# A two-layer block with two mixtures of experts on one Trainium2 core: listed tokens for the last layer's routed experts, and gathered rows as the stationary operand

## The chip, the cores and the metric

One core of one Trainium2 chip (trn2) runs the whole block in one launch. The metric is the device time of that core in microseconds (us). All operands lie in DRAM at the start, and the result must be in DRAM at the end. Engines are named as in the profile: PE is TensorE's matmuls, PEld its weight loads, DVE is VectorE, ACT is ScalarE, POOL is GpSimd, SP is SyncE, which issues most DMAs; a "q" behind a name (PEq, SPq) is the sequencer that feeds the engine.

## The reference

B = 8, S = 256, D = 256, so 2048 tokens, held as 16 tiles of 128. Four residual steps follow each other:

```python
x = x + tanh(g_xattn[0]) * decayed_scan(layernorm(x), ctx, ctx)       # q * scan of k*v, decay 0.9
x = x + tanh(g_ffn[0])   * moe32(layernorm(x))                        # 32 experts, 8 of them per token
x = x + tanh(g_xattn[1]) * windowed_attention(layernorm(x), ctx, ctx) # 16 heads, |i-j| <= 64
x = x + tanh(g_ffn[1])   * switch(layernorm(x))                       # 1 of 2 experts, and a shared one
```

The first mixture, for one token h: the eight chosen experts e have weights w_e, and a shared expert of twice the width is added.

```python
routed = sum_e w_e * (silu(h @ w_gate[e].T) * (h @ w_up[e].T)) @ w_down[e].T   # 256 -> 128 -> 256
shared = silu(h @ sh_gate.T) * (h @ sh_up.T) @ sh_down.T
```

The last layer, with HIDDEN = 1024. A token's row goes to the expert with the larger gate score; to the other expert it goes as a row of zeros, so that expert still adds relu(b1) @ w2 + b2:

```python
one_hot = one_hot(argmax(softmax(xf @ gate_w.T)), 2)
masked  = xf[None] * one_hot.T[:, :, None]
routing = sum_n (relu(masked[n] @ w1[n] + b1[n]) @ w2[n] + b2[n])
shared  = relu(xf @ sw1 + sb1) @ sw2 + sb2
```

## The kernel before

**Arithmetic.** Every matmul operand is split into two 16-bit halves, hi and lo, and a product is three matmuls (`three`, lines 1589 to 1592: hi by hi, hi by lo, lo by hi) into one PSUM group. "A triple" below is one such call. The program is one block for each engine, with the order of the work written out by hand and semaphores between the engines; `since(engine, sem, count)` is a wait for a count.

**Expert tiles (first layer).** Each token's row is listed for its eight experts. The lists are filled up to whole tiles of 128 rows: 160 tiles, worked on as 80 pairs (`TPAIRS`), four pairs to a body (`BODY`), 20 bodies. Body 0 is straight-line code, bodies 1 to 19 are a loop on TensorE (line 1767), with a 12-register load of expert offsets at its head (`offsets`, line 1746). GpSimd gathers the rows of a pair by indirect DMA (line 573). TensorE turns them (`tile_turn`, line 1707, 8 transposes); ScalarE and VectorE evict the turned rows (`tile_turn_hi`, `tile_turn_lo`, lines 753 and 1277). `tile_gate_up` (line 1720) takes a 128x128 block of the expert's weights as the stationary operand, at an address that is a register, and lets the 128 turned rows stream: 8 triples, that is 24 matmuls of 128 columns. The result has hidden units in partitions. ScalarE applies silu, VectorE the product, both split it (`tile_silu`, `tile_gated`, `tile_hidden_hi`, `tile_hidden_lo`), and `tile_down` (line 1736) takes the hidden block as it lies for the stationary operand: 2 triples of 256 columns. ScalarE copies the output to SBUF, SP stores it to `y_rows`. Gate and up run one pair behind the turn, down two behind.

**First eight pairs.** Beside them VectorE works out the slots' weights (`slot_weight`, line 1207), one in each of the first eight steps.

**Attention.** For each of eight batches `attend` (PE line 1994) works through the score groups, values and projections; GpSimd fetches, for the batch three ahead, the eight `y_rows` of each token (`fetch`, line 580), and VectorE adds them to X (`add_rows`, line 1408). X lives in SBUF.

**Last layer.** Tokens go in four chunks of 512. For each chunk there are 24 units: 8 hidden blocks of 128 for each of three sources (`sources`, line 1913: the rows for the shared expert, and the rows masked for expert 0 and for expert 1). A unit is `hidden` (line 1923: 2 triples of 512 columns), ScalarE's relu (`relu_chunk`, line 891), VectorE's two splits (lines 1557 and 1559) and `second` (line 1938: 4 triples of 256 columns into four half banks that add up over the chunk's 24 units). The masks come from `difference` (line 1915), which multiplies the difference of the two gate rows, spread over 128 columns, with the chunk's rows, and from VectorE's `source` (line 1524). At the end of a chunk VectorE adds the four half banks to X (`add_switched`, line 1541), after GpSimd has added the bias row (line 647), and SP stores the chunk to the output (line 440). The rows of later chunks are normalized, turned and split beside the units of the chunk before (`turn_rows`, `turn`, `turn_hi`, `turn_lo`). The loop on every engine is over chunks (TensorE: line 2061).

## Time and profile before

| | |
|---|---|
| median of three runs (lowest to highest) | 1152.07 us (1151.72 to 1153.0) |
| the profiled execution's own time | 1154.46 us |
| its span | 1152.7 us |
| granted TensorE clock, mean | 0.892 |
| busy: PE / PEld | 947.7 us (82%) / 689.2 us (60%) |
| busy: DVE / ACT / POOL | 679.5 us (59%) / 478.6 us (42%) / 439.9 us (38%) |
| moved in HBM | 66.00 MB read, 25.17 MB written |

The span is the profiled execution from its first instruction to its last; its own time is 1.8 us longer, and 2.4 us above the median of the runs. By the slices of the page four stages follow each other: up to some 160 us the scan, the routing and the shared expert; to about 446 us the loop of expert tiles; from about 537 to 888 us the attention; and from 888.3 us to the last product at about 1147.8 us the last layer. A "granted clock" of 1.00 in a row is TensorE's full 2.4 GHz. Bracketed times at the end of a timeline row are idle time before it and what released it.

### The profile page before, as it was taken

What the parts mean: (1) busy time and instruction counts of PE and PEld (TensorE: products, weight loads), DVE (VectorE), ACT (ScalarE), POOL (GpSimd) and SP (SyncE); (2) the same over time, 40 slices, a digit from 0 to 9 for tenths busy, and PEclk for the clock granted to TensorE, in tenths of its full rate; (3) what the DMA queues carried; (4) which work ended last, traced back from release to release, by engine and by line L of the source; (5) the groups of instructions that cost most, each with busy time, mean ns of one, the idle gap of its engine ahead of it and who ended that gap; (6) DMA issues with size and microseconds to landing.
All of it is one profiled execution on the core that took longest, in us unless ns stands there. A gap on an engine that the chain in (4) does not pass through costs nothing.

```text
span 1152.7 us, 23768 instructions
## 1 busy us (share of the span) xinstructions
PE 947.7 (82%) x8314; PEld 689.2 (60%) x8315; DVE 679.5 (59%) x1392; ACT 478.6 (42%) x803; POOL 439.9 (38%) x410
## 2 busy tenths in 40 slices
PE   4365578888888885147998899989988999999998
PEld 3233366777777774115666566666766666666665
DVE  6985877333333334677576856759555655555544
ACT  4668624555455554225343342433543222222221
POOL 4868165555755543784453624521101100000000
PEclk9578579999999997658798987979989999999999
DMA  6355134655454584551211202110000000000000
GB/s 239 92 168 159 53 108 132 225 155 153 139 163 147 150 138 148 190 162 39 70 54 30 74 24 68 46 36 1 11 10 1 1 1 19 1 18 0 19 1 20
DMA packets 48649, 94.05 MB, mean 82 GB/s; under 512 B 7632, under 2 KB 30160, under 8 KB 48464
## 3 DMA queue, kind: packets, MB, share of 16 engines
q1 hardware_dynamic: 34768, 55.52, 14.8%
q0 software_dynamic: 13824, 37.77, 12.7%
q8 instruction: 36, 0.59, 0.2%
q14 instruction: 21, 0.17, 0.0%
HBM read 66.00 MB, written 25.17 MB: 79 GB/s over the span
## 4 chain that ended last, share of the span: by engine, by line
PE 61%; DVE 16%; POOL 9%; issue 8%; ACT 3%; DMA 2%; DVEq 0%; SPq 0%; ACTq 0%; POOLq 0%
PE ps L1590 17%; PE ps L1592 14%; PE ps L1591 14%; POOL HT L586 8%; PE ps L1717 3%; DVE X L1416 3%; PE ps L1881 2%; PE ps L1878 2%; PE ps L1828 1%; DVE nm L1357 1%; PE ps L1825 1%; PE ps L1848 1%; PE ps L1609 1%; PE ps L1858 1%; DVE big L1039 1%
## 5 line engine op out<-in xcount | busy, mean ns | idle before, releaser
L573 POOL DMA_INDIRECT HT<-h_rows,decs x160 | 155.2, 970 | 142.7 <-PE ps L1717 82.8
L586 POOL DMA_INDIRECT HT<-y_rows,slot_of x128 | 135.0, 1054 | 72.1 <-issue 36.0
L1590 PE MATMUL ps<-big,H_hi 128*128 128x256 f16 (+1 forms) x544 | 149.2, 274 | 6.3 <-DVE H_lo L1294 2.8
L1591 PE MATMUL ps<-big,H_hi 128*128 128x256 f16 (+1 forms) x544 | 149.1, 274 | 0.0
L1592 PE MATMUL ps<-big,H_lo 128*128 128x256 f16 (+1 forms) x544 | 148.4, 273 | 0.0
L897 ACT ACTIVATE act_s<-ps,cols 128x512 f32<-128x512 f32 x96 | 65.9, 687 | 176.0 <-PE ps L1592 175.9
L1590 PE MATMUL ps<-stage,big 128*128 128x128 f16 x640 | 134.8, 226 | 3.3 <-issue 2.7
L1592 PE MATMUL ps<-stage,big 128*128 128x128 f16 x640 | 135.4, 227 | 0.0
L1591 PE MATMUL ps<-stage,big 128*128 128x128 f16 x640 | 132.0, 222 | 0.0
L850 ACT ACTIVATE TM<-ps 128x768 f32<-128x768 f32 x64 | 51.9, 810 | 168.8 <-PE ps L1858 168.8
L1557 DVE CAST H_hi<-act_s 128x512 f16<-128x512 f32 x96 | 47.0, 489 | 105.9 <-ACT act_s L897 105.4
L1590 PE MATMUL ps<-big 128*128 128x512 f16 (+2 forms) x224 | 76.2, 340 | 11.0 <-DVE big L1053 11.0
L1357 DVE TENSOR_REDUCE nm<-ps 128x4 f32<-128x768 f32 x64 | 60.9, 952 | 40.2 <-PE ps L1828 40.1
L1288 DVE SCALAR_TENSOR_TENSOR prod<-ps,act_s 128x256 f32<-128x256 f32 x80 | 33.8, 423 | 79.1 <-ACT act_s L763 79.1
L1416 DVE SCALAR_TENSOR_TENSOR X<-HT,weight_of,X 128x256 f32 (+1 forms) x128 | 66.8, 522 | 21.1 <-DMA HT<-y_rows,slot_of 12.3
L1294 DVE TENSOR_TENSOR H_lo<-prod,H_hi 128x256 f16<-128x256 f32 x80 | 35.8, 448 | 71.4 <-ACT H_hi L770 71.4
L1717 PE MATMUL ps<-identh,HT 128*128 128x128 f16 x640 | 49.8, 222 | 32.9 <-issue 31.6
L1591 PE MATMUL ps<-big 128*128 128x512 f16 (+2 forms) x224 | 76.1, 340 | 0.0
L1592 PE MATMUL ps<-big 128*128 128x512 f16 (+2 forms) x224 | 75.9, 339 | 0.0
L1825 PE MATMUL ps<-maskb,identb 128*128 128x384 bf16 x128 | 47.7, 373 | 32.8 <-DVE nm L1357 25.9
L1590 PEld LDWEIGHTS ps<-big,H_hi 128*128 128x128 f16 x544 | 53.1, 98 | 32.8 <-issue 5.8
L1590 PEld LDWEIGHTS ps<-stage,big 128*128 x640 | 62.4, 98 | 15.8 <-issue 4.4
(306 smaller groups left out, 2544.8 us busy)
## 6 DMA issues: line engine op xcount, KB each, us to landing
y_rows<-HT SPq DMA_DIRECT2D x80, 256.0 KB, 2.2
ew_raw<-in_wexp SPq DMA_DIRECT2D x14, 384.0 KB, 3.6
qa<-in_wexp SPq DMA_DIRECT2D x13, 384.0 KB, 3.2
TM<-in_wrest SPq DMA_DIRECT2D x9, 480.0 KB, 3.7
pc_raw<-in_wexp SPq DMA_DIRECT2D x7, 384.0 KB, 3.8
HT<-h_rows,decs POOLq DMA_INDIRECT x160
ew_raw<-in_wrest SPq DMA_DIRECT2D x5, 480.0 KB, 4.0
TM<-in_ctx SPq DMA_DIRECT2D x4, 512.0 KB, 8.7
```

The costliest lines, as they stand in the source:

```text
L573: nc.gpsimd.indirect_dma_start(out=G[:, s % BODY, 2 * D * j:2 * D * j + 2 * D], out_offset=None, in_=h_rows, in_offset=bass.IndirectOffset ...
L586: nc.gpsimd.indirect_dma_start(out=Z[:, (g // 2) * TOP_K + k, :], out_offset=None, in_=y_rows, in_offset=bass.IndirectOffsetOnAxis(ap=slot ...
L850: nc.scalar.activation(PT[:, n % 4, :, :], ps[:, 0:2, 0:2 * SPAN], ACT.Exp).then_inc(exp_done, 1)
L897: nc.scalar.activation(act_s[:, u % 2, :], ps[:, u % 2, :], ACT.Relu, bias=cols[:, C_B1 + u:C_B1 + u + 1], scale=1.0 / WS).then_inc(relu_d ...
L1357: nc.vector.tensor_reduce(o, ps[:, a:a + 2, 0:2 * SPAN].rearrange("p a (g q) -> p a g q", g=2), AX.X, ALU.max, negate=True).then_inc(max_d ...
L1416: nc.vector.scalar_tensor_tensor(xt, Z[:, (g // 2) * TOP_K + k, :], weight_of[:, t, k], xt, ALU.mult, ALU.add).then_inc(z_added, 1)
L1557: nc.vector.tensor_copy(H_hi[:, u % 4, :], act_s[:, u % 2, :]).then_inc(h_hi_done, 1)
L1590: nc.tensor.matmul(o, a_hi, b_hi, start=start, stop=False, **kw)
L1591: nc.tensor.matmul(o, a_hi, b_lo, start=False, stop=False, **kw)
L1592: return nc.tensor.matmul(o, a_lo, b_hi, start=False, stop=stop, **kw)
L1717: last = nc.tensor.transpose(ps16[2 * part + q % 2][:, at:at + P], G[:, q, src:src + P], identh[:, :])
L1825: nc.tensor.matmul(ps[:, bank, 0:2 * SPAN], identb[:, :], maskb[:, qt, :], start=True, stop=False, skip_group_check=True)
```

## The change

It has two parts, and some things that hang on them.

*Expert tiles.* In `tile_gate_up` the operands change places: the 128 gathered and turned rows of a tile are stationary, and the weights stream, 128 columns of gate and 128 of up side by side in one matmul of 256. So there are 4 triples a pair instead of 8. The result now has rows in partitions, and must be turned before the down product: `tile_turn_hidden` (4 transposes), a copy by VectorE (`tile_hidden_turned`), then `tile_down`, which runs three pairs behind the turn instead of two. ScalarE evicts the whole turn (1024 elements, `tile_turned`), and VectorE takes over the copy of the output (`tile_out`). Bodies 0 and 1 are straight-line code, the loop runs over bodies 2 to 19.

*Last layer.* The shared expert keeps its 32 units of 512 tokens. For the routed experts the tokens are listed by expert: those of expert 0 first, those of expert 1 behind them. The list makes eight steps of 256, each for one expert, and a ninth, step 0, for the 256 slots in which the two lists meet, worked on for expert 1 here and for expert 0 in their own step. A row whose expert is the other one in such a step is struck out by the diagonal matrix that turns it (`diagonals`, `turn2`). So there are 9 x 8 units of 256 tokens; the expert of a step is a register that is added to the weights' address (`expert2`, `block_at`). What the unselected expert adds, relu(b1) @ w2, is worked out once for both experts (`floor_rows`, in the first batch of the attention) and added to the bias row, and each routed unit subtracts its own expert's part (`split`). The gates are matmuls of one column (`gates`); ranks and lists come from matmuls and some thirty small operations of VectorE (`ranks2`, `lists2`, `slots2` and others). Rows go to `h2_rows` in DRAM and X, after the shared expert, to `x3_rows`; GpSimd gathers both for a step and scatters the step's result to the output, step 0's to `x3_rows` (`fetch_rows`, `fetch_x`, `store_x`).

The loop over chunks is gone: all 104 units (`LAST`) are straight-line code on every engine. The diff, cut to its core:

```diff
+UB = HIDDEN // P
+SU = 2 * P
+STEPS2 = TOK // SU + 1
+FIRST = NC * UB
+LAST = FIRST + STEPS2 * UB
+ECOLS = UB * 2 * D
...
+        LOW_GATES, HIGH_GATES, RANK, LIST = 6, 10, 12, 19
...
@@ SyncE @@
-            for c in range(NC):
-                sp.wait_ge(y_added, Y_AHEAD + c + 1)
-                sp.dma_start(out[:, CT * c:CT * c + CT, :], X[:, CT * c:CT * c + CT, :]).then_inc(x_out, 16)
+            for n in range(B):
+                if n == B - 2:
+                    sp.wait_ge(y_added, 1)
+                    sp.dma_start(x3_rows[:, 0:CT, :], X[:, 0:CT, :]).then_inc(x3_stored, 16)
+                store_rows2(n)
+            for c in range(1, NC):
+                sp.wait_ge(y_added, c + 1)
+                sp.dma_start(x3_rows[:, CT * c:CT * c + CT, :], X[:, CT * c:CT * c + CT, :]).then_inc(x3_stored, 16)
@@ GpSimd @@
-            inverse_root(6 + B, FFN_EARLY, NT)
...
+            for n in range(B):
+                rows2_lo(n)
+                if n == 1:
+                    routing_constants()
+                if n % 2:
+                    add_bias2(n // 2)
+                if n == B - 3:
+                    inverse_root(6 + B, FFN_EARLY, NT)
+            def fetch_rows(s):
+                if s >= 4:
+                    pool.wait_ge(turns[2].turned, B + s - 3)
+                for h in range(2):
+                    nc.gpsimd.indirect_dma_start(
+                        out=G2[s % 4][:, h, :], out_offset=None, in_=h2_rows,
...
+            def store_x(s):
+                pool.wait_ge(y_added, NC + s + 1)
...
+            for s in range(4):
+                fetch_rows(s)
+            pool.wait_ge(x3_stored, 16 * NC)
+            fetch_x(0)
+            fetch_rows(4)
+            store_x(0)
+            pool.wait_ge(z_moved[0], IN_BASE + 64)
+            for s in range(1, 4):
+                fetch_x(s)
+            for s in range(1, STEPS2):
+                if s + 4 < STEPS2:
+                    fetch_rows(s + 4)
+                store_x(s)
+                if s + 3 < STEPS2:
+                    fetch_x(s + 3)
@@ ScalarE @@
-                nc.scalar.activation(gT[:, q % 2, 0:2 * D], ps16[q % 2], ACT.Copy).then_inc(gt_hi_done, 1)
+                nc.scalar.activation(gT[:, q % 2, :], ps16[q % 2], ACT.Copy).then_inc(gt_done, 1)
...
-                    nc.scalar.activation(Y[:, (q - 2) % BODY, :], ps[:, 4 + q % 2, :], ACT.Copy).then_inc(y_done, 1)
@@ VectorE @@
-                nc.vector.tensor_copy(gT[:, q % 2, 2 * D:4 * D], ps16[2 + q % 2]).then_inc(gt_lo_done, 1)
+            def tile_hidden_turned(s, q):
+                dve.wait_ge(h_turned, s + 1)
+                since(dve, dn_done, s - 1)
+                nc.vector.tensor_copy(HTt[q % 2], ps16[6 + q % 2][:, 0:4 * P]).then_inc(ht_done, 1)
+            def tile_out(s, q, uses):
+                dve.wait_ge(dn_done, s + 1)
+                since(dve, y_stored[q % BODY], 16 * uses)
+                nc.vector.tensor_copy(Y[:, q % BODY, :], ps[:, 4 + q % 2, :]).then_inc(y_done, 1)
             def tile_step(i, q):
-                tile_turn_lo(s, q)
+                if later(i) or q >= 3:
+                    tile_out(s - 3, q - 3, i if q >= 3 else i - 1)
+                if later(i) or q >= 2:
+                    tile_hidden_turned(s - 2, q - 2)
                 if later(i) or q >= 1:
                     tile_gated(s - 1, q - 1)
                     tile_hidden_lo(s - 1, q - 1)
...
+            def add_routed(k):
+                dve.wait_ge(d_done, FIRST + UB * k + UB)
+                dve.wait_ge(z_moved[k % 4], IN_BASE + 64 * (k // 4) + 32)
+                xk = one(X2[:, k % 4, :, :])
+                nc.vector.scalar_tensor_tensor(xk, ps[:, 4 + k % 2, :], tgw[:, 3:4], xk, ALU.mult, ALU.add)\
+                    .then_inc(y_added, 1)
@@ TensorE, expert tiles @@
                 for j in range(2):
-                    for which in range(2):
-                        for k in range(KC):
...
-                            last = three(ps[:, 2 + q % 2, which * 2 * P + j * P:which * 2 * P + j * P + P],
-                                         w_hi, w_lo, g[0], g[1], k == 0, k == KC - 1)
+                    o = ps[:, 2 + q % 2, j * 2 * P:j * 2 * P + 2 * P].rearrange("p (w n) -> p w n", w=2)
+                    for k in range(KC):
...
+                        last = three(o, g[0], g[1], w_hi, w_lo, k == 0, k == KC - 1)
...
+            def tile_turn_hidden(s, q):
+                pe.wait_ge(th_lo_done, s + 1)
+                since(pe, ht_done, s - 1)
+                for part, t in enumerate((H_hi, H_lo)):
+                    for j in range(2):
...
+                        last = nc.tensor.transpose(ps16[6 + q % 2][:, at:at + P], t[:, q % BODY, j * P:j * P + P],
...
             def tile_down(s, q, at):
-                pe.wait_ge(th_lo_done, s + 1)
+                pe.wait_ge(ht_done, s + 1)
...
                     tile_turn(s, q)
+                    if later(i) or q >= 3:
+                        tile_down(s - 3, (q - 3) % BODY, at[2 * q:2 * q + 2])
                     if later(i) or q >= 1:
-                        tile_gate_up(s - 1, (q - 1) % BODY, at[2 * q + 2:2 * q + 4])
+                        tile_gate_up(s - 1, (q - 1) % BODY, at[2 * q + 4:2 * q + 6])
                     if later(i) or q >= 2:
-                        tile_down(s - 2, (q - 2) % BODY, at[2 * q:2 * q + 2])
+                        tile_turn_hidden(s - 2, (q - 2) % BODY)
...
             tile_body(0)
-            with pe.Fori(1, BODIES) as i:
+            tile_body(1)
+            with pe.Fori(2, BODIES) as i:
@@ TensorE, attention and last layer @@
+            def floor_rows():
...
+                for n in range(2 * UB):
...
+                    last = three(ps[:, 4, 0:D], f_hi, f_lo, wr_hi[:, w], wr_lo[:, w], n == 0, n == 2 * UB - 1)
...
+            def hidden(n, at):
...
+                else:
+                    q = (n - FIRST) // UB
+                    pe.wait_ge(turns[2].hi_done, B + q + 1)
+                    pe.wait_ge(turns[2].lo_done, B + q + 1)
+                    for k in range(KC):
+                        last = three(ps[:, n % 2, 0:SU], block_at(n, at, wr_hi, k, P), block_at(n, at, wr_lo, k, P),
+                                     gT2[:, q % 2, k, :], gT2[:, q % 2, KC + k, :], k == 0, k == KC - 1)
...
+                    if u == 0:
+                        pe.wait_ge(y_added, NC + max(k - 1, 0))
+                    tiles, bank = 2, 4 + k % 2
...
+            for n in range(LAST):
+                if n + 2 == FIRST:
+                    at = expert2()
+                if n + 2 < LAST:
+                    hidden(n + 2, at)
...
+                if n == LOW_GATES:
+                    pe.wait_ge(gd_ready, 1)
+                    pe.wait_ge(x_added, B)
+                    pe.wait_ge(turns[2].lo_done, B - 2)
+                    for k in range(B - 2):
+                        gates(k)
+                if n == HIGH_GATES:
+                    pe.wait_ge(turns[2].lo_done, B)
...
+                if n >= FIRST - 4 and (n + 4) % UB == 0 and n + 4 < LAST:
+                    turn2((n + 4 - FIRST) // UB)
+                second(n, at)
```

## Rows read from the trace of the kernel before

**Rows 1.** Stages by window: stretch, length, busy us PE PEld DVE ACT POOL, PEclk, DMA, GB/s.

```profile
160.00:188.00 28.00, 24.21 (x266) 20.21 (x267) 21.13 (x40) 12.27 (x26) 18.71 (x18) 0.88 0.49 148
330.00:385.00 55.00, 48.87 (x608) 41.04 (x608) 19.29 (x48) 28.75 (x65) 30.24 (x32) 1.00 0.51 152
540.00:590.00 50.00, 47.13 (x381) 32.62 (x380) 33.90 (x65) 19.54 (x30) 22.46 (x22) 0.83 0.17 49
950.00:1015.00 65.00, 64.41 (x444) 43.41 (x443) 34.93 (x63) 17.46 (x26) 2.36 (x1) 1.00 0.02 9
```

**Rows 2.** Timeline, TensorE's weight loads of line 1717: start us, length us, [idle <-releaser].

```profile
399.95 0.46 PEld L1717 LDWEIGHTS ps<-identh,HT 128*128 128x128 f16 x8 [1.76 <-issue]
...
403.00 0.54 PEld L1717 LDWEIGHTS ps<-identh,HT 128*128 128x128 f16 x8
...
408.97 0.54 PEld L1717 LDWEIGHTS ps<-identh,HT 128*128 128x128 f16 x8
...
413.75 0.46 PEld L1717 LDWEIGHTS ps<-identh,HT 128*128 128x128 f16 x8 [1.79 <-issue]
```

**Rows 3.** Timeline of TensorE's matmuls, one pair's gate and up.

```profile
403.56 0.22 PE L1590 MATMUL ps<-stage,big 128*128 128x128 f16 x1
...
404.06 0.22 PE L1590 MATMUL ps<-stage,big 128*128 128x128 f16 x1
...
405.07 0.23 PE L1590 MATMUL ps<-stage,big 128*128 128x128 f16 x1
```

**Rows 4.** Register operations at lines 1592 and 1590 between 404.05 and 405.1 us; ns, starts.

```profile
L1592 PEldq FUSED_REGOPS  x5: 46/46/46, 404.1 to 405.1; - x5
L1590 PEldq FUSED_REGOPS  x4: 42/46/46, 404.2 to 405.0; - x4
```

**Rows 5.** Timeline of TensorE's matmuls in the last layer, where halves of a unit begin.

```profile
960.95 0.27 PE L1590 MATMUL ps<-big,H_hi 128*128 128x256 f16 x1
...
962.26 0.38 PE L1590 MATMUL ps<-HT,big 128*128 x1
...
963.56 0.27 PE L1590 MATMUL ps<-big,H_hi 128*128 128x256 f16 x1
```

**Rows 6.** Timeline of VectorE in the same pass of the tile loop.

```profile
400.71 0.42 DVE L1281 COPY stage<-ps 128x512 f16<-128x512 f16 x1 [0.85 <-PE ps L1717]
```

**Rows 7.** Groups by line; busy us, mean ns of one, idle before and its releaser.

```profile
L820 ACT ACTIVATE big<-big 128x1024 f16<-128x1024 f32 x8 | 8.5, 1057 | 0.3
...
L1345 DVE SCALAR_TENSOR_TENSOR prod<-ps,rows 128x512 f32<-128x512 f32 x8 | 5.5, 682 | 0.0
...
L514 POOL TENSOR_TENSOR big<-big 128x512 f16<-128x512 f32 x8 | 11.2, 1417 | 1.8 <-ACT big L719 1.6 <-POOL row_no L546 0.2
...
L586 POOL DMA_INDIRECT HT<-y_rows,slot_of x128 | 135.0, 1054 | 72.1 <-issue 36.0 <-DMA y_rows<-HT 23.5 <-DVE X L1416 12.6
```

**Rows 8.** Waits of TensorE from 540 to 590 us; us in total, times, longest.

```profile
PE ps L1609 <- DVE H_hi L1433: 0.4, 1, 0.4
```

**Rows 9.** Timeline of TensorE's matmuls of the first layer's logits.

```profile
40.79 0.19 PE L1590 MATMUL ps<-gw_hi,HT 128*128 128x32 f16 x1
...
40.95 0.19 PE L1590 MATMUL ps<-gw_hi,HT 128*128 128x32 f16 x1
```

**Rows 10.** Timeline of GpSimd at the start of the last layer.

```profile
902.25 1.12 POOL L458 TENSOR_TENSOR rstd<-veps,halfs 128x4 f32<-128x4 f32 x1 [34.05 <-DVE veps L939]
903.34 2.35 POOL L647 TENSOR_TENSOR X<-X,tgb 128x1024 f32 x1
```

**Rows 11.** Timeline of the end.

```profile
1148.03 1.66 DVE L1547 SCALAR_TENSOR_TENSOR X<-ps,tgw,X 128x256 f32<-128x256 f32 x4 [2.06 <-PE ps L1592]
1149.72 0.33 SPq L440 DMA_DIRECT2D out_x<-X  x1
```

**Rows 12.** Page, part 6: the y rows' gathers, us from issue to landing.

```profile
HT<-y_rows,slot_of POOLq DMA_INDIRECT x128, 2.8
```

**Rows 13.** Line 586 alone: ns min, median and max of one, first and last start.

```profile
L586 POOL DMA_INDIRECT HT<-y_rows,slot_of x128: 942/954/2337, 449.4 to 754.6; - x128
```

More of the change, by code:

```diff
@@ L57 @@
 BODIES = TPAIRS // BODY
-EPAD = 4
+EPAD = 6
 RAWS = 5
@@ L651, in _ @@
+            for n in range(4):
+                pool.wait_ge(z_moved[n], IN_BASE + 64 * ((STEPS2 - 1 - n) // 4 + 1))
         @block.scalar
```

656 lines of the change are left out of this document (453 added, 203 removed).

## The prediction, made before the changed kernel ran

> **What bounds the kernel now.** I read the table of stages first [rows 1]. TensorE is busy 86 to 99% of each of its four stretches, so TensorE's own time is the question, and the stages have different limits.
>
> In the expert tiles of the first layer the chain keeps coming back to TensorE's "issue". One pass of the loop, four pairs of tiles, takes 413.75 - 399.95 = 13.80 us [rows 2]: steps of about 3.0 us between the turns of successive pairs, and at the loop's edge 1.79 us in which TensorE's weight queue waits for nothing that the profile shows. Within a pair the reader is to see two paces [rows 3]: nine 128-column matmuls in 0.50 us (0.056 each), then twelve in 1.01 us (0.084 each). The second pace is that of the register operations [rows 4]: one FUSED_REGOPS at line 1590 and one at 1592 for each triple of matmuls, one such step every 0.25 / 2 = 0.125 us, because the weight's address comes from a register. A pair needs 16 of them for gate and up and 4 for down; with the semaphore and arithmetic steps between them, some 24 x 0.125 = 3.0 us: the pair's time. The columns alone would take less: 24 + 8 matmuls of 128 columns (0.056) and 6 of 256 (0.109, below) = 2.45 us. So TensorE's sequencer bounds this stage.
>
> In the last layer TensorE is busy 64.41 of 65 us at granted clock 1.00 [rows 1], and the columns bound it: a unit's second half (12 matmuls of 256 columns) lasts 962.26 - 960.95 = 1.31 us, its first half (6 of 512) 1.30 [rows 5]. That is 0.109 per 256 columns and 2.61 us a unit, 96 units.
>
> **Expert tiles: what changes.** Gathered rows become the stationary operand, so a gate-and-up triple streams 256 columns (gate and up side by side) and there are 4 triples a pair instead of 8. Register steps fall to 8 + 4 + about 5 = 17, or 2.1 us. Columns become 8 turns + 4 new turns of the hidden rows (12 x 0.056 = 0.67) and 18 matmuls of 256 columns (1.96) = 2.63 us. Columns, not the sequencer, now set the pair.
>
> New on the path: the hidden rows are turned at the end of a pair, copied by VectorE, and used by the down product after the next turn. A copy of that shape starts about 0.3 us after the turn's columns (399.95 + 0.46 to 400.71) and lasts 0.42 [rows 2, 6]: 0.7 us, of which the next turn hides 0.46, so 0.25 us of wait in three pairs of four; the edge hides the fourth. It is nothing if the sequencer's wait comes earlier, 0.7 if the copy queues behind the new eviction of the output on VectorE (0.68 by line 1345, its nearest row [rows 7]). That eviction leaves ScalarE, which gets one of 1024 elements (1.06 by line 820 [rows 7]) for one of 512: both engines have about 2 us of work a pair and stay below 2.9.
>
> The edge (2.0 us of sequencer work with its 12-register load) is today exposed because the sequencer is the slower part. Ahead of a slower array it can run ahead; I take about half as hidden, bounds all and nothing. One pass: 4 x 2.63 + 3 x 0.25 + 1.0 = 12.3 us, 3.07 a pair against 3.45. Over the 72 pairs after the first eight: -27 us; bounds 4 x 2.63 + 3 x 0.7 + 1.8 = 14.4 (+11) and 4 x 2.63 + 0.7 = 11.2 (-47).
>
> The first eight pairs are bound by VectorE, which also works out the slot weights there (21.13 of 28 us [rows 1]); it gets about 0.6 us more in each: +4. The pipeline is one stage deeper at its end: +1. **Sum -22.**
>
> The Trainium skill (TensorE: Matmul & The Clock Gate, Back-to-back issue gap) states that a stream of load and matmul pairs runs at about 81 ns per matmul at 128 columns. That fits the 0.084, and would make it the array's pace rather than the registers'; but the turns, loads and matmuls of 128 columns too, run 8 in 0.46 us, 0.057 each [rows 2], so the trace agrees only where an address is in a register. By that page 12 turns would cost 0.97 instead of 0.67 us a pair, an estimate, and the sum of this part would be near 0.
>
> **Attention.** The floor rows add 48 matmuls of 256 columns to the first batch: 48 x 0.109 = 5.2 us. There TensorE is busy 47.13 of 50 us [rows 1] and waits only 0.4 us for the turned queries, the one wait that could take them in [rows 8], so nothing hides them: **+5** (bounds +2 and, at the half clock that part of this stretch has, +10).
>
> **Last layer.** The shared expert keeps 32 units of 512 tokens, 32 x 2.61 = 83.5 us. The two routed experts take 64 such units today; listed, 9 steps of 256 tokens with 8 units of half the columns: 72 x 12 x 0.109 = 94.2. Saved: 250.6 - 177.7 = 72.9. The gate differences go: 4 x 6 matmuls of 512 columns, 5.2 us; they are replaced by 96 matmuls of one column at 0.027 each (six take 0.16 [rows 9], there with 32 columns): 2.6. Turning the gathered rows costs 9 x 8 x 0.056 = 4.0; ranks and lists about 0.6. Register steps in a routed unit: 8 + 1 = 1.1 us, under its 1.31.
>
> Waits. (a) The low gates stand in front of the seventh unit's second half and wait for a chain: ScalarE's cast of the rows (0.6, half of line 820), GpSimd's low part 1.42, its bias addition 2.35, its root 1.12 [rows 7, 10], then rows and eviction on VectorE (0.7 + 0.7) = 6.9 us. Before, neither the bias addition nor the root stood in front of a matmul. TensorE arrives some 4.5 us after the chain begins (a second half, a turn, two first halves): 2.4 us idle; bounds 0 and 6. (b) Step 0 needs the last shared addition: four operations of 1.66 / 4 [rows 11] after the last product, less one first half: 1.3. (c) Step 0's x rows: after that addition a store (1152.7 - 1149.72 = 3.0 to the end of the span) and two gathers, 1.7 + 3.0 + 1.3 + 2.8 = 8.8 us, under the step's 10.9. Step 1's wait for step 0's scatter and a gather: 2 x (1.3 + 2.8) = 8.2 [rows 7, 12]; hidden too, with some 2 us to spare. If they were late the price is that excess, once, since four buffers then run ahead. (d) At the end one addition (0.8), two scatters (2 x 1.25) and a landing as for a gather (2.8; no scatter is in this trace, so I allow 2 to 6) replace the 4.7 us from 1148.03 to 1152.7 [rows 11, 12]: +1.4. The routing arithmetic on VectorE (some 1.5 us a unit in the worst units) lies in the 1.5 us that its two splits leave of each 2.61; +1 for what doesn't.
>
> Sum: -72.9 - 5.2 + 2.6 + 4.0 + 0.6 + 2.4 + 1.3 + 1.4 + 1 = **-65** (bounds -69 and -54).
>
> **Total.** 1154.46 - 22 + 5 - 65 = 1072.5 for the profiled execution; the median of the runs lies 2.4 below it, so **1070**.
>
> **Rivals.** (A) The tile stage gains nothing: the hop through VectorE, or an edge as exposed as today, gives back what the columns save. For it: the 0.7 us copy on the path and the untouched 2 us edge. Against: 17 register steps instead of 24. Time 1070 + 22 = 1092; with the bound of 14.4 us a pass 1103. (B) The array does better: the sequencer hides the whole edge and the gates don't wait: 1070 - 20 - 3 = 1047. For it: columns of 2.63 us leave the sequencer with its 2.1 half a microsecond a pair to run ahead. (C) GpSimd's queue sets the routed steps. Each step has six indirect transfers, and they cost 0.95 us in the median [rows 13], 1.05 on average, with some 0.3 of issue between them (36.0 us in 128) [rows 7]; 6 x 1.35 = 8.1 us under a step's 10.9. The slowest in this trace took 2.34: 6 x 2.64 = 15.8, +4.9 a step, +44: 1114. The Trainium skill (SBUF — State Buffer, A bandwidth-pool intuition that's wrong) has the mechanism: while VectorE runs an operation that takes the port pair it shares with GpSimd, no descriptors can be written. The routed steps have such an operation in every unit, but a short one, and the mean of line 586 was read partly beside a VectorE that was two thirds busy (33.90 of 50 us [rows 1]). (D) **Slower than before**: the same queue, place and count, if scatters to memory, of which no row exists, hold GpSimd longer: 82 us more over 9 steps is 20 us a step, 3.3 us a transfer on average; from there on the change loses. No row comes near.
>
> **How the numbers follow.** Forecast 0.60, A 0.20, B 0.12, C 0.06, D 0.02. Range: 1045 to 1100 takes in the forecast, B and nearly all of A. About 0.2% (2.3 us) is what a measurement here can tell from no change; only D and a stack of mishaps reach it: faster 0.97, same 0.01, slower 0.02.
>
> **What would show it.** After: a pass of the tile loop of 12 to 12.6 us with the down product waiting for VectorE's copy and fewer FUSED_REGOPS per pair; the last layer's units at 2.61 and then 1.31 us, a step at 10.9; one wait of a few us ahead of the gate matmuls; TensorE idle at no step's start. Wrong would be: a pass of 13.8, waits of VectorE for gathers in the steps, or a granted clock below 1.00 there.

## The result and the profile after

The changed kernel took 1101.27 us in the median of four runs (1099.95 to 1108.07), beside 1152.49 for the kernel before: a ratio of 0.9568, interval 0.9527 to 0.9609. I had forecast 1070 and a range of 1045 to 1100. It is faster by 51 us where I expected 82, and lies 1.3 us beyond the range, among the times that I had given to rival A. In a second session it took 1101.87 (ratio 0.9576, 0.9532 to 0.9619).

Where the 31 us went is seen when both spans are cut at the same events: the first turn of the expert tiles, the first projection of the attention, the first and the last down product of the last layer, the end. The starts are read from the timelines; of the changed kernel there are two profiles. The forecast column is worked out from the prediction's terms (of the 5.2 us of gate differences, 1.3 lay in the attention's stretch).

| stretch, us | before | changed | changed, second profile | forecast |
|---|---|---|---|---|
| start to first turn | 160.7 | 160.1 | 157.7 | 160.7 |
| expert tiles | 296.0 | 296.3 | 295.8 | 274 |
| attention | 434.5 | 441.9 | 438.0 | 438.2 |
| last layer's products | 256.5 | 196.1 | 193.9 | 191.6 |
| last product to the end | 5.1 | 12.0 | 12.0 | 6.5 |
| span | 1152.7 | 1106.4 | 1097.4 | 1071 |

So three things are to be explained: the tiles' part gained nothing (22 us missing), the end is 5.5 us longer than forecast, and the last layer's products take 2 to 5 us more than forecast. The table of stages of the changed kernel, columns as in [rows 1]:

```profile
160.00:188.00 28.00, 20.06 (x190) 16.47 (x191) 19.70 (x38) 11.71 (x20) 17.05 (x18) 0.89 0.41 118
...
330.00:385.00 55.00, 46.51 (x490) 38.48 (x489) 29.74 (x66) 28.55 (x49) 30.79 (x34) 1.00 0.52 154
...
1015.00:1080.00 65.00, 65.00 (x618) 58.25 (x616) 47.91 (x108) 25.68 (x54) 34.86 (x35) 1.00 0.24 75
```

In the tile loop TensorE is now less busy than before (46.51 of 55 us, against 48.87 in [rows 1]) and no faster. In the routed steps it is busy without a gap.

**One pass of the tile loop.** TensorE's matmuls in the changed kernel: line 2024 is the turn, the product with `act_s` the down product, the bracket the idle time and its releaser. (The profile calls the buffer of the turned hidden rows `act_s` here.)

```profile
400.84 0.62 PE L2024 MATMUL ps<-identh,HT 128*128 128x128 f16 x8 [1.57 <-issue]
401.30 0.27 PE L1898 MATMUL ps<-big,act_s 128*128 x1
...
403.48 0.61 PE L2024 MATMUL ps<-identh,HT 128*128 128x128 f16 x8
404.34 0.28 PE L1898 MATMUL ps<-big,act_s 128*128 x1 [0.24 <-DVE act_s L1461]
...
406.61 0.61 PE L2024 MATMUL ps<-identh,HT 128*128 128x128 f16 x8
407.38 0.28 PE L1898 MATMUL ps<-big,act_s 128*128 x1 [0.16 <-DVE act_s L1461]
...
409.64 0.61 PE L2024 MATMUL ps<-identh,HT 128*128 128x128 f16 x8
410.40 0.28 PE L1898 MATMUL ps<-big,act_s 128*128 x1 [0.16 <-DVE act_s L1461]
```

The first pair lasts 403.48 - 400.84 = 2.64 us: my 2.63 us of columns, without a wait. The next two last 3.13 and 3.03, with the down product waiting for VectorE's copy (line 1461); its weight loads stand idle 0.33 to 0.41 us there. The copy itself and the rows of TensorE's sequencer around that wait and at the loop's edge, in the same pass:

```profile
409.84 0.42 DVE L1461 COPY act_s<-ps 128x512 f16<-128x512 f16 x1 [0.68 <-PE ps L2049]
```

```profile
L99 PEldq EVENT_SEMAPHORE  x1: 51/51/51, 409.2 to 409.2; - x1
...
L1898 PEldq FUSED_REGOPS  x1: 46/46/46, 410.3 to 410.3; - x1
...
L2087 PEldq COMPARE_BRANCH  x1: 215/215/215, 412.2 to 412.2; - x1
...
L2065 PEldq TENSOR_LOAD <-decs x1: 1089/1089/1089, 412.7 to 412.7; - x1
```

The rows of "PEldq" are those of TensorE's sequencer. Between 409.2 and 410.3 us it has none: it stands until the copy has ended (409.84 + 0.42 = 410.26), and goes on with the register step of the down product at 410.3. At the edge it branches at 412.2, only 0.2 us before the array turns the pair's hidden rows (412.43), and then does 2 us of edge work, the load of 1.09 us in it. The next turn's weights come at 414.25, after 1.62 us of idle time. The edge is nearly as open as before (1.79 in [rows 2]). The Trainium skill (Perfetto Trace Analysis, Sequencer-only Instruction) says of an instruction of the sequencer alone that its wait for semaphores is sat out there, and that the profile shows it only from the moment they are met; the trace agrees, with its 1.0 us without a row. In all 18 passes the branch comes 0.20 to 0.22 us ahead of the hidden rows' turn. A median pass is 13.52 us, against 13.79 before.

**The end.** TensorE's last matmul, VectorE's last addition, GpSimd's two scatters, and the closing operation of GpSimd's sequencer in the changed kernel; then, in the kernel before, that operation and GpSimd's last addition:

```profile
1094.44 0.27 PE L1900 MATMUL ps<-big,H_lo 128*128 x1
1094.75 0.75 DVE L1847 SCALAR_TENSOR_TENSOR big<-ps,tgw,big 128x512 f32<-128x512 f32 x1 [1.02 <-PE ps L1900]
1095.78 0.97 POOL L774 DMA_INDIRECT out_x<-big,TM  x1 [7.36 <-DVE big L1847]
1097.05 0.98 POOL L774 DMA_INDIRECT out_x<-big,TM  x1 [0.30 <-issue]
...
L113 POOLq DRAIN  x1: 6437/6437/6437, 1099.7 to 1099.7; - x1
```

```profile
L107 POOLq DRAIN  x1: 4292/4292/4292, 1053.3 to 1053.3; - x1
```

```profile
1053.20 2.35 POOL L647 TENSOR_TENSOR X<-X,tgb 128x1024 f32 x1 [63.10 <-DVE stage L1025]
```

The scatters have landed at 1099.5. What follows is 6.44 us of a closing drain on GpSimd. The kernel before had one too, but 99 us ahead of its end, where nobody waited for it. Its row of 4.29 us begins while the last addition still runs (until 1055.55), so from that addition's end on it lasts 2.05 us.

**The last layer.** TensorE's waits in the changed kernel from 898 to 940 us, and windows of ten microseconds:

```profile
PE ps L1917 <- DVE HT L1191: 2.8, 1, 2.8
PE ps L1898 <- DVE HT L1191: 2.6, 1, 2.6
PE ps L1898 <- DVE H_lo L1728: 1.9, 2, 1.4
```

```profile
898.00:908.00 10.00, 9.79 (x74) 7.27 (x74) 8.28 (x17) 4.19 (x7) 3.06 (x3) 1.00 0.07 26
908.00:918.00 10.00, 7.18 (x53) 5.15 (x52) 8.76 (x19) 3.41 (x7) 4.37 (x3) 1.00 0.16 57
918.00:928.00 10.00, 7.40 (x104) 5.33 (x102) 4.87 (x9) 2.47 (x4) 4.83 (x4) 0.78 0.08 28
928.00:938.00 10.00, 9.49 (x59) 6.17 (x58) 6.37 (x10) 3.56 (x6) 3.74 (x2) 0.88 0.27 105
```

The second row is the wait for the gates that I had forecast. The wait of the first row, at the turn of unit 4, I had not forecast; and behind the two the granted clock falls to 0.78 and 0.88 in the mean of ten microseconds, that is, part of them at 1.2 instead of 2.4 GHz. VectorE and GpSimd ahead of that turn:

```profile
907.75 2.73 DVE L1728 TENSOR_TENSOR H_lo<-act_s,H_hi 128x512 f16<-128x512 f32 x1
910.40 0.74 DVE L1550 SCALAR_TENSOR_TENSOR X<-ps,tgw,X 128x512 f32<-128x512 f32 x1
```

```profile
907.39 2.54 POOL L735 TENSOR_TENSOR X<-X,tgb 128x1024 f32<-128x1024 f32 x1
```

A split that takes 0.69 us elsewhere took 2.73 beside GpSimd's bias addition. Then come the last batch's addition, its statistics and a row of normalizing, and only then the eviction for which TensorE's turn waits: 2.8 us idle, 3.2 from the start of one matmul to the start of the next.

### The profile page after: what moved, and what is told of

It is laid out like the page before. It is cut to its first block, busy times and chain, and to the rows that moved or that the text cites. A ratio compares the mean times of both kernels' runs of the same rounds, so it can differ in the third digit from the quotient of the medians.

```text
span 1106.4 us, 22297 instructions
## 1 busy us (share of the span) xinstructions
PE 874.6 (79%) x7596; PEld 656.5 (59%) x7597; DVE 729.5 (66%) x1559; ACT 471.9 (43%) x748; POOL 503.6 (46%) x483
## 4 chain that ended last, share of the span: by engine, by line
PE 52%; DVE 20%; issue 11%; POOL 10%; ACT 4%; DMA 2%; DVEq 0%; SPq 0%; ACTq 0%; POOLq 0%
PE ps L1898 13%; PE ps L1899 12%; PE ps L1900 12%; POOL HT L644 8%; DVE X L1596 3%; DVE act_s L1461 2%; PE ps L2205 2%; PE ps L2202 2%; PE ps L2049 2%; DVE nm L1537 1%; PE ps L2152 1%; PE ps L2024 1%; PE ps L2149 1%; PE ps L2172 1%; DVE big L1198 1%
## 5 line engine op out<-in xcount | busy, mean ns | idle before, releaser
L906 ACT ACTIVATE stage<-ps 128x1024 f16<-128x1024 f16 x80 | 80.7, 1011 | 30.6 <-PE ps L2024 30.6
L1898 PE MATMUL ps<-big,stage 128*128 x320 | 88.9, 278 | 0.3 <-ACT stage L906 0.3
L1899 PE MATMUL ps<-big,stage 128*128 x320 | 88.8, 278 | 0.0
L1900 PE MATMUL ps<-big,stage 128*128 x320 | 88.4, 276 | 0.0
L1898 PE MATMUL ps<-big,H_hi 128*128 (+1 forms) x272 | 74.7, 275 | 3.4 <-DVE H_lo L1728 1.9
L656 POOL TENSOR_TENSOR stage<-big,H_lo 128x1024 f16<-128x1024 f32 x8 | 18.0, 2245 | 127.3 <-ACT H_lo L971 127.2
L1899 PE MATMUL ps<-big,H_hi 128*128 (+1 forms) x272 | 74.8, 275 | 0.0
L1900 PE MATMUL ps<-big,H_lo 128*128 (+1 forms) x272 | 74.7, 275 | 0.0
L1898 PE MATMUL ps<-big 128*128 128x256 f16 (+1 forms) x240 | 66.8, 278 | 9.9 <-DVE big L1212 9.9
L1467 DVE COPY HT<-ps 128x512 f32<-128x512 f32 x80 | 54.9, 686 | 22.6 <-PE ps L1900 22.4
L1461 DVE COPY act_s<-ps 128x512 f16<-128x512 f16 x80 | 33.9, 424 | 54.2 <-PE ps L2049 54.2
L2178 PE MATMUL ps<-nmT,headsel 128*128 128x192 bf16 x256 | 67.4, 263 | 0.0
L1899 PE MATMUL ps<-big 128*128 128x256 f16 (+1 forms) x240 | 66.7, 278 | 0.0
L1900 PE MATMUL ps<-big 128*128 128x256 f16 (+1 forms) x240 | 66.6, 277 | 0.0
L1577 DVE TENSOR_TENSOR ew_raw<-TM,big 128x768 f16<-128x768 f32 x64 | 62.2, 973 | 5.3 <-ACT big L989 5.0
```

Of the source, the lines that this page charges most:

```text
L906: nc.scalar.activation(gT[:, q % 2, :], ps16[q % 2], ACT.Copy).then_inc(gt_done, 1)
L1577: nc.vector.tensor_tensor(P_lo[:, n % 4, :, :], PT[:, n % 4, :, :], P_hi[:, n % 4, :, :], ALU.subtract)\
L1898: nc.tensor.matmul(o, a_hi, b_hi, start=start, stop=False, **kw)
L1899: nc.tensor.matmul(o, a_hi, b_lo, start=False, stop=False, **kw)
L1900: return nc.tensor.matmul(o, a_lo, b_hi, start=False, stop=stop, **kw)
L2178: nc.tensor.matmul(o, headsel[:, at_h, :], nmT[:, kt * WINDOW:kt * WINDOW + SPAN], start=False, stop=False, skip_group_check=True)
```

## The experiments

**Theory S** (the sequencer never gets ahead): TensorE's sequencer stands at a wait in every pair, so it reaches the edge hardly ahead of the array, and the edge's 2 us lie open whatever the columns take. **Rival R**: an edge stops the array for 1.6 us by itself. All edits are on the changed kernel. It ran again beside the runs oldtiles, down_behind and edge; the kernel before ran beside every one, and the ratios are to it.

### The changed kernel again, and with the old tiles

> The changed kernel once more, unaltered, as the yardstick for the variants that run beside it. Its first profiled execution took 1108.1 us and its other runs 1100 to 1102.5. If the 6 to 8 us between them lie in the closing drain of GpSimd (6.4 us at the end of that profile) or in the granted clock of one stretch, a second profile shows it: a drain of about 4.3 us as in the kernel before, or another clock between 885 and 950 us. If the two profiles agree stage by stage, the spread is not of one stage.

Measured: 1101.87 us, its profile 1097.4 us of span. The drain was 6.437 us again. Stage by stage the two profiles differ up to the first turn (160.1, 157.7), in the attention (441.9, 438.0) and in the last layer (196.1, 193.9), in the last two with other granted clocks; the drain does not vary.

> The last layer's part of the change alone: the expert tiles are as in the kernel before. By the two profiles the tile stage takes the same time in both kernels (285.6 us before, 286.1 after, from its first turn to the first projection 296.0 and 296.3), so this should run like the changed kernel, 1098 to 1104 us. If the tiles' part gave the 22 us that I forecast and some other stage lost them, it would be 1123.

The edit puts the tile functions of all three engines back as they were before; only the last layer's part of the change is left:

```diff
@@ TensorE @@
...
-                    tile_turn_hidden(s - 2, (q - 2) % BODY)
+                    tile_down(s - 2, (q - 2) % BODY, at[2 * q + 2:2 * q + 4])
...
@@ ScalarE @@
...
-                tile_turned(s, q)
+                tile_turn_hi(s, q)
...
@@ VectorE @@
...
-                    tile_hidden_turned(s - 2, q - 2)
+                tile_turn_lo(s, q)
...
```

Measured: 1101.32 us (1098.37 to 1106.95), ratio to before 0.9582 (0.9547 to 0.9617), beside 0.9576 for the changed kernel. Its tile stage took 296.7 us, beside 296.3 and 295.8. The tiles' part of the change is worth nothing that these runs can tell, and the last layer's part is all of the gain.

### Taking the wait away, and taking the edge away

> One edit on the changed kernel: in the tile loop TensorE does a pair's down product behind the next gate-and-up instead of ahead of it. Theory S (the sequencer never gets ahead): TensorE's sequencer itself stands at the wait for VectorE's copy of the turned hidden rows, once a pair, so it reaches the loop's edge only 0.5 us ahead of the array and its 2.0 us of edge work lie open. With gate-and-up (1.31 us) over the copy, the 0.3 us waits go and the sequencer, with 2.1 us of steps against 2.63 us of columns, gains some 0.5 us in each pair: a pass of 10.7 to 11.5 us instead of 13.5, in all 34 to 48 us less, 1053 to 1067 us. Rival R (the edge costs what it costs): only the waits go, the edge stays open with its 1.6 us: a pass of 12.2 us, 22 us less, about 1079. Rival V (VectorE's chain is late all the same, since its copy of the output now stands ahead of that copy): a pass stays at 13.5, no change.

```diff
                     tile_turn(s, q)
-                    if later(i) or q >= 3:
-                        tile_down(s - 3, (q - 3) % BODY, at[2 * q:2 * q + 2])
                     if later(i) or q >= 1:
                         tile_gate_up(s - 1, (q - 1) % BODY, at[2 * q + 4:2 * q + 6])
+                    if later(i) or q >= 3:
+                        tile_down(s - 3, (q - 3) % BODY, at[2 * q:2 * q + 2])
```

Measured: 1085.09 us, ratio 0.9409 (0.9377 to 0.9442); a median pass of 12.15 us. That is R's number, not S's. The weight loads of turns and of hidden rows tell why (the turns are at line 2024):

```profile
345.14 0.45 PEld L2024 LDWEIGHTS ps<-identh,HT 128*128 128x128 f16 x8 [1.52 <-issue]
347.73 0.49 PEld L2024 LDWEIGHTS ps<-identh,HT 128*128 128x128 f16 x8
350.25 0.11 PEld L2049 LDWEIGHTS ps<-identh,H_hi 128*128 128x128 f16 x2 [0.17 <-DVE H_lo L1454]
350.44 0.49 PEld L2024 LDWEIGHTS ps<-identh,HT 128*128 128x128 f16 x8
```

All pairs now take 2.63 to 2.70 us, but the edge is still 1.52. Another wait has taken the place of the one removed: the turn of the hidden rows waits for their low half (line 1454), which is ready at the moment in which it is needed, and the branch now comes 0.02 us ahead of that turn. So both theories are left standing here.

> One edit on the changed kernel: two bodies to a pass of the tile loop, and the 12-register load for the next body stands inside the body before it, ahead of the wait for VectorE's copy; the order of the products is as in the changed kernel. Theory S: the load's 1.1 us lie under the wait at which the sequencer stands anyway, and a branch comes only every second body: a body of 12.2 to 12.6 us instead of 13.5, 17 to 24 us less, 1077 to 1084 us; the waits of 0.3 us for VectorE's copy stay, in all four pairs now. Rival R (the edge's idle time is not the load's): no more than the branch, 0.2 us a body, 4 us less.

```diff
...
-            with pe.Fori(2, BODIES) as i:
-                tile_body(i)
...
+            with pe.Fori(1, BODIES // 2 - 1) as i:
+                tile_body(2 * i, 0)
+                tile_body(2 * i + 1, 1)
...
                     tile_turn(s, q)
+                    if q == 1:
+                        load_offsets(i + 1, 1 - par, 6 if isinstance(i, int) and i == BODIES - 1 else 3 * BODY)
...
```

Measured: 1081.72 us, ratio 0.9397 (0.9374 to 0.9421): S's numbers. The bodies alternate, 12.7 us with the branch and 11.8 without, 12.3 in the mean. The load of registers costs next to nothing where the sequencer stands anyway: pairs with it take some 3.1 us, the others beside them 3.0 to 3.1. The loads of the down product's weights (`act_s`) keep their wait, and the edge, every second body, is down to 0.41:

```profile
345.07 0.10 PEld L1898 LDWEIGHTS ps<-big,act_s 128*128 128x128 f16 x1 [0.33 <-issue]
347.73 0.45 PEld L2024 LDWEIGHTS ps<-identh,HT 128*128 128x128 f16 x8 [0.41 <-issue]
350.35 0.49 PEld L2024 LDWEIGHTS ps<-identh,HT 128*128 128x128 f16 x8
351.25 0.10 PEld L1898 LDWEIGHTS ps<-big,act_s 128*128 128x128 f16 x1 [0.41 <-issue]
```

> The two edits of the tile loop together: the down product behind the next gate-and-up, and two bodies a pass with the register load inside the body. Alone they gave a pass of 12.15 us (four pairs at 2.64 and an edge of 1.6) and of 12.6 us (four pairs at 3.05 and 0.4 for a branch every second body) against 13.5. If the two add up, since one takes the waits and the other the edge: 4 x 2.64 + 0.2 to 0.4 = 10.8 to 11.0 us, 43 to 46 us less than the changed kernel, 1055 to 1059 us. If the load needs the wait under which it lay (theory S: the sequencer then has 0.5 us of slack a pair, four pairs to 1.1 us of load, so it should still be hidden, but only behind waits that come late): up to 1.1 us a body comes back, 12.0 us, 1075.

Measured: 1067.61 us, ratio 0.9266 (0.9246 to 0.9286), with bodies of 11.9 and 11.0 us in turn, 11.4 in the mean: between the two expectations. Pairs of 2.64 alternate with pairs of 2.8 to 3.4 where the load or the branch stands. With the wait for the copy gone, the load has lost part of its cover.

> The two edits of the tile loop as in the run with both (a pass of 11.87 us, in steps of 2.64 and of 2.8 to 3.4 us where the register load and the branch stand), and VectorE's order in a step changed: product, copy of the turned hidden rows, low half, and only then the copy of the output, which stood first. Theory S, mended: the sequencer's lead cannot grow past any wait on a result that has only just come; with both edits that is the low half of the hidden rows, which VectorE finishes some 0.1 us ahead of its turn, because the 0.69 us copy of the output stands ahead of it. Without that it is ready 1.2 to 1.4 us ahead, the lead reaches that, and the load's 1.1 us and the branch's 0.5 are mostly under the array: a body of 10.6 to 11.1 us, 13 to 21 us less than with both edits alone. Rival: load and branch stop the array by themselves, whatever the lead: 11.9, no change.

```diff
                 s = i * BODY + q
-                if later(i) or q >= 3:
-                    tile_out(s - 3, q - 3, i if q >= 3 else i - 1)
-                if later(i) or q >= 2:
-                    tile_hidden_turned(s - 2, q - 2)
                 if later(i) or q >= 1:
                     tile_gated(s - 1, q - 1)
+                if later(i) or q >= 2:
+                    tile_hidden_turned(s - 2, q - 2)
+                if later(i) or q >= 1:
                     tile_hidden_lo(s - 1, q - 1)
+                if later(i) or q >= 3:
+                    tile_out(s - 3, q - 3, i if q >= 3 else i - 1)
```

Measured: a median body of 10.64 us, 0.1 more than four times the columns of a pair; in all 1059.76 us, ratio 0.9236 (0.9191 to 0.9281). In the median that is 8 us less than with both edits, where 13 to 21 were expected, and the two intervals overlap: the tile stage of its profile is 13.6 us shorter, but the attention 4.9 longer. So it is the body that tells here, and not the whole time. Nor do all bodies run at 10.64: TensorE waits 3.4 us for gathered rows once in the middle of the stage and 3.1 in four waits at its end. The weight loads of the turns, across a branch and a register load, and those two rows:

```profile
344.65 0.49 PEld L2025 LDWEIGHTS ps<-identh,HT 128*128 128x128 f16 x8
347.28 0.49 PEld L2025 LDWEIGHTS ps<-identh,HT 128*128 128x128 f16 x8
349.92 0.49 PEld L2025 LDWEIGHTS ps<-identh,HT 128*128 128x128 f16 x8
```

```profile
L2094 PEldq COMPARE_BRANCH  x1: 215/215/215, 346.1 to 346.1; - x1
...
L2066 PEldq TENSOR_LOAD <-decs x1: 850/850/850, 349.2 to 349.2; - x1
```

No load waits. The branch now comes at 346.1, 1.0 us before the pair's hidden rows are turned (347.12), where in the changed kernel it was 0.2 us; so it is in seven of the eight passes. The same branch and the same load stop nothing once the sequencer is ahead of them: R falls, and S holds with the addition that its lead ends at the first wait on a result that has only just come.

### The last layer's first units

> One edit on the changed kernel, in the last layer: turns, evictions and gate products of the shared expert's first units are set one to five units later (turns of the rows from batch 5 on at units 6, 8 and 9 for 5, 7 and 8; all gates at unit 11 for 6 and 10; ranks and lists a unit later), and the inverse root stands ahead of the last bias addition on GpSimd. In the changed kernel TensorE waits 3.2 us at the turn of unit 5 for VectorE (statistics of the last batch, and a split of 2.73 us beside GpSimd's bias addition), in two profiles another 3.0 at the low gates, and has a stretch at granted clock 0.5 behind one of them. Theory W (these waits and the clock behind them are what the last layer lost against the forecast): from its first to its last product 196.1 or 193.9 us become 188 to 189, 1093 to 1096 us in all. Rival: the chain of VectorE and GpSimd is as long as before and the wait only moves to unit 11 or to the first turn of the gathered rows: 193 to 196 us, no change.

```diff
...
-        TURN_AT = {2: 2, 3: 3, 4: 4, 5: 5, 6: 7, 7: 8}
-        EVICT_AT = {3: 2, 4: 3, 5: 4, 6: 5, 8: 6, 9: 7}
-        LOW_GATES, HIGH_GATES, RANK, LIST = 6, 10, 12, 19
...
+        TURN_AT = {2: 2, 3: 3, 4: 4, 5: 6, 6: 8, 7: 9}
+        EVICT_AT = {3: 2, 4: 3, 5: 4, 7: 5, 9: 6, 10: 7}
+        LOW_GATES, HIGH_GATES, RANK, LIST = 11, 11, 13, 20
...
```

Measured: 1095.35 us (1093.67 to 1100.72), but from first to last product 193.8 us: no better than the changed kernel's second profile. The rival holds: the wait at unit 4 stayed at 3.2 us, the one for the gates went, one of 1.9 us came at another turn. The 6.5 us in the median are not from this stage; in its profile the attention took 433.4 us.

> The changed kernel, with its last layer's first units spread in another way than in the run gates: no turn, eviction or row of stage data in the unit in which VectorE does the last batch's statistics (unit 4), the rows of batches 4 to 7 turned at units 6, 7, 9 and 10, all gates at unit 12, ranks and lists two units later than in the changed kernel. In the run gates the wait of 3.2 us at unit 4 stayed and one of 1.9 us came at a later turn, because VectorE had 2.5 us of statistics on top of two splits (1.1), rows (0.65) and eviction (0.6) in units of 2.61 us. Theory W, mended (VectorE is the late one in these units, by its own work and not by the length of a chain): with that work spread TensorE waits nowhere for more than 1 us in the first twelve units, the granted clock stays at 1.00 there, and from the first to the last product it takes 187 to 190 us instead of 193.8 to 196.1: 1092 to 1098 us in all. Rival: the wait comes back at another turn or at unit 16, 193 us or more.

```diff
...
+        ROWS_AT = {2: 1, 3: 2, 4: 5, 5: 6, 6: 8, 7: 9}
+        TURN_AT = {2: 2, 3: 3, 4: 6, 5: 7, 6: 9, 7: 10}
+        EVICT_AT = {3: 2, 5: 3, 7: 4, 8: 5, 10: 6, 11: 7}
+        LOW_GATES, HIGH_GATES, RANK, LIST = 12, 12, 14, 21
...
```

Measured: 189.2 us from first to last product, inside the expectation; in all 1095.74 us (1088.19 to 1101.55), ratio 0.9537 (0.9502 to 0.9572), an interval that overlaps the changed kernel's. Its waits of TensorE in the first 40 us, and the ten-microsecond windows that held the waits before:

```profile
PE ps L1898 <- DVE H_lo L1728: 2.4, 3, 1.4
```

```profile
895.25:905.25 10.00, 10.00 (x73) 6.94 (x72) 9.76 (x20) 4.54 (x8) 6.29 (x4) 1.00 0.15 55
905.25:915.25 10.00, 9.01 (x64) 6.07 (x63) 9.90 (x17) 4.74 (x9) 4.81 (x3) 1.00 0.21 81
915.25:925.25 10.00, 10.00 (x149) 7.37 (x148) 7.35 (x10) 2.76 (x5) 3.84 (x2) 1.00 0.15 54
```

The wait of 1.4 us, above the 1 us that I had expected at most, stands at the stage's first down product, in this kernel as in the one before. VectorE is busy 9.76 and 9.90 of 10 us. It was the late engine there, and spreading its work took the two long waits away; the clock stayed at 1.00.

### The closing drain

> One edit on the changed kernel: SyncE instead of GpSimd waits for the last scatters to land, so GpSimd reaches its closing drain 1.5 us earlier. In all four profiles of the changed kernel and its variants that drain takes 6.44 us and the span ends 12.0 us after the last product; in the kernel before it took 4.29 us, 99 us ahead of the end. If the drain has a fixed length from the last instruction on, the end comes 1.4 to 1.7 us earlier (10.4 us after the last product). If the drain waits for the transfers themselves, or starts over with them, 12.0 as now.

```diff
@@ GpSimd @@
-            for n in range(4):
-                pool.wait_ge(z_moved[n], IN_BASE + 64 * ((STEPS2 - 1 - n) // 4 + 1))
@@ SyncE @@
+            for n in range(4):
+                sp.wait_ge(z_moved[n], IN_BASE + 64 * ((STEPS2 - 1 - n) // 4 + 1))
```

```profile
L113 POOLq DRAIN  x1: 8930/8930/8930, 1091.7 to 1091.7; - x1
```

Measured: 10.4 us from the last product to the end instead of 12.0. The drain starts beside the scatters and ends 6.4 us after the second one (the scatter ends at 1094.2, the drain at 1100.65). In the changed kernel the scatter ended at 1098.03 and the drain ran its 6.44 us only from 1099.69 on, behind the wait for the landing: a fixed time from GpSimd's last instruction or its last wait, whichever ends later. One run and one profile, and no less in all (1102.61 us), with the attention at 441.9.

> One edit on the changed kernel: behind the wait for the last scatters GpSimd does one small memset. The kernel before closed GpSimd with an addition and a drain of 4.29 us, the changed kernel with a scatter and a drain of 6.44 us. If the kind of the last instruction sets the length, the drain is 4.29 us here and the end comes about 2 us earlier, less the memset; if it goes by what GpSimd did over the whole run, it is 6.44 again and the end comes no earlier.

```diff
                 pool.wait_ge(z_moved[n], IN_BASE + 64 * ((STEPS2 - 1 - n) // 4 + 1))
+            nc.gpsimd.memset(before2, 0.0)
```

```profile
L113 POOLq DRAIN  x1: 6665/6665/6665, 1088.7 to 1088.7; - x1
```

Measured: the drain ends 6.44 us after the memset (1088.89 to 1095.33), and the span 12.1 us after the last product. One run, of 1097.29 us. The kind of the last instruction does not set it. Why it is 2.05 us behind the last instruction in the kernel before and 6.44 in all of these stays open.

### All edits together

> All edits together: the three of the tile loop, the spread of the last layer's first units, and SyncE instead of GpSimd waiting for the last scatters (it ended 10.4 instead of 12.0 us after the last product). If they add up: 1101.9 - 34 (both) - 13 to 21 (order) - 4 to 6 (units) - 1.6 (tail) = 1039 to 1049 us.

Measured: 1054.62 us (1046.48 to 1059.53, six runs), ratio to before 0.9155 (0.9121 to 0.9189), some 47 us less than the changed kernel. Its profile has a tile stage of 253.5 us, 189.2 us of products in the last layer and 10.4 us at the end; the attention took 440.4. The expectation had counted 13 to 21 us for the order, which gave 8; from 1059.76, less 4.7 for the units and 1.6 for the tail, 1053.5 would follow, so the edits add up. Two things lie between it and the 1049 expected at most: the attention's spread, and a new bound, which the run order met too, seen in TensorE's waits from 276 to 296 us and in GpSimd's rows:

```profile
PE ps L2025 <- DMA HT<-h_rows,decs: 3.5, 1, 3.5
```

```profile
277.14 2.73 POOL L569 MEMSET qa<- 128x1024 f16 x3
280.02 0.96 POOL L633 DMA_INDIRECT HT<-h_rows,decs  x1 [0.15 <-issue]
281.29 0.95 POOL L633 DMA_INDIRECT HT<-h_rows,decs  x1 [0.30 <-issue]
282.54 0.95 POOL L633 DMA_INDIRECT HT<-h_rows,decs  x1 [0.30 <-issue]
```

GpSimd issues a gather every 1.25 us, two for a pair: 2.50 us under a pair of 2.64. After anything else that it does (here memsets of 2.73 us) it needs some 2.73 / 0.14 = twenty pairs to catch up.

## Why the prediction was right and wrong

- **Columns of a pair, 2.63 us: right.** 2.64 in the pair behind the edge, and 2.63 or 2.64 in three pairs of four of the run order, 2.7 in the fourth.
- **The hop through VectorE, 0.25 us in three pairs: right in kind, too small.** Those pairs take 0.4 to 0.5 more than the columns; 0.3 to 0.4 of it is the wait, the rest the slow start of the products behind it. In a pass that is some 1.3 us instead of 0.75: +0.5.
- **The edge half hidden, 1.0 us: wrong, and this is the step that failed.** It stood open with some 1.7 us in most passes: +0.7. "Ahead of a slower array it can run ahead", I wrote. I compared two sums, 2.1 us of register steps against 2.63 of columns, as if the sequencer were free between them. But it stands at every wait that isn't met yet, and the change had put in a wait that is met last in each pair, 1.9 us ahead of the branch (410.3 and 412.2 in the rows above). I had priced that wait as array time, 0.25 us in three pairs, and did not ask what it does to the lead. A pass took 13.52 us instead of 12.3, from the edge and the hop together: over the loop some -5 us instead of -27.
- **The first eight pairs, +4: not where I put it.** The first eight took 30.2 us instead of 29.3: +0.9. Pairs nine to twelve took 20.6 instead of 16.1: +4.5. VectorE's new copies stand in one queue with the slot weights, and with 3 us of constants after them, for which TensorE's down product waited once 4.4 us. About that stand the granted clock was 0.50 (1.2 GHz) from 196.6 to 203.4 us; in the kernel before it was 0.50 from 190.5 to 193.9. That the sum of +5.4 is near my +4 and +1 is luck.
- **Rival A came true**, with both reasons that I had named for it. I gave it 0.20. Its upper time, 1103, left out the +5 beside the loop; with them it is 1108. The question that would have raised it is where the sequencer stands when the branch comes.
- **81 ns at 128 columns: not here.** The twelve turns of a pair start 0.056 us apart. The Trainium skill (TensorE: Matmul & The Clock Gate, Back-to-back issue gap) states about 81 ns; by it I had estimated a sum near 0 for this part, which came about for another reason.
- **Attention, +5: not decided, for a spread that I had not named.** Two profiles give +7.4 and +3.5 for the stretch (+3.7 forecast). In all the profiles of kernels with the floor rows it lasts between 431.0 (gates2) and 441.9 us, though none of the edits touches it, at granted clocks of 0.83 to 0.96 in the forty microseconds from 75 us into it. The changed kernel's own runs lie 8 us apart, more than the 2.3 us that I thought a measurement could tell. I can't tell the floor rows' share from that spread.
- **The last layer's units, right to the tenth.** A step takes 10.93 to 10.95 us (10.9 forecast); TensorE is busy 65.00 of 65 us. Step 0's wait for the last shared addition was 1.3 us, as forecast, though the terms that I gave for it (1.66 less a first half of 0.65) come to 1.0.
- **Rivals C and D: no.** A scatter takes GpSimd 0.99 us in the median (0.97 to 1.20), a gather 1.0, so a step's six take some 7.8 us under 10.9, and TensorE waited for none.
- **The gate wait, 2.4 us: right in size (2.6 of idle time), in one profile of two.** In the second profile TensorE ran at 1.2 GHz for 6.8 us behind the wait at unit 4, and did not wait at the gates. I had missed that wait: I let VectorE's routing arithmetic lie in "the 1.5 us that its two splits leave", and had not added the last batch's addition and statistics, nor the rows and evictions (1.25 us a unit), that stand there too. With the clock that fell behind it, that is 2 to 5 us. The run gates2, with that work spread, shows it: 189.2 us, 2.4 less than forecast.
- **The end, +1.4: wrong by 5.5.** I counted scatters and landing, not that the engine which ends last brings its own closing drain onto the path. The kernel before had the row, 99 us ahead of its end. The landing, by contrast, took 1.5 us and not 2.8.

## What to carry to other kernels

When an edit makes an array shorter than its sequencer's work, ask not how the two sums compare but where the sequencer last stood still: at a loop's edge its lead is what it gathered since the last wait that was met late. Put such waits behind the longest work that doesn't need them, order the producer's queue so that their results come early, and put register loads where the sequencer waits anyway. And when the last work of a kernel moves to another engine, look up how long that engine takes to close.

## What the hardware showed

- GpSimd's closing drain ends 6.44 us after its last instruction or its last wait, whichever is later, in the changed kernel and in every variant here (6.437 us by its row wherever it began behind both), whatever that instruction was; 2.05 us after the last instruction in the kernel before.
- VectorE's split with two SBUF operands took 2.73 us instead of 0.69 beside a GpSimd addition of 2.54 us that began 0.36 us ahead of it; it ended 0.55 us after that addition. The Trainium skill (SBUF — State Buffer, SBUF: two separate sides) describes an exclusive lock of a port pair that the two share, with the loser blocked for the whole instruction; the trace agrees with a block rather than with a sharing.
- Behind a stand of 3.2 us of TensorE the granted clock fell in the same place of the program in one profile and only behind the next stand in another (a mean of 0.79 from 901 to 911 us in the second profile, of 1.00 and then 0.78 in the first, some 10 us later in the program; in both it was the lower level, 1.2 GHz, for 6.8 us). The two cases differ by 2.3 us of the last layer.
